# A transformer layer on 8 cores: x of token group 1 loaded behind the value weights, group 0 in a sequence of its own, threshold and query-weight loads moved

## Chip, cores, metric

One Trainium2 chip, 8 cores. Each core runs the same program on its own data. The metric is the device time of the slowest core in microseconds (us).

## What is computed

```python
xn = layernorm(x)                      # x: 2 x 8192 x 1024
Q, K = rope(xn @ Wq + bq, xn @ Wk + bk);  V = xn @ Wv + bv
s = softmax_causal(Q K^T / 8) V @ Wo + bo          # 16 heads of 64
Wt = sign(W) * min(round(|W| / (mean|W| + 1e-6)), 1)   # for W_fc and W_proj
g = silu(layernorm(gelu(xn @ Wt_fc.T)) @ Wt_proj.T)    # hidden size 4096
return x + s * g
```

Both FFN matrices are made ternary by a threshold, half the mean of the absolute values of the whole matrix. So all of W_fc and W_proj (32 pieces of 128 x 1024 each, 512 KB) is read once for the sums and once more to be used.

## The kernel before

Cores 0 to 3 have batch 0, cores 4 to 7 batch 1. Each core computes K and V of all 8192 tokens of its batch and the rest for its own 2048 tokens. The stages follow one another: the KV stage (16 token groups of 512), the query stage (16 parts), the first FFN product (32 hidden chunks), then attention with the second FFN product and the output projection as side work.

**A KV group** g has four blocks of 128 tokens. SyncE loads x (`load_x`, L364, 512 KB per block) into `xt`, which has one buffer per block; so the load of a block of group g waits until that block of group g−1 is normalised. VectorE takes statistics (`stats`, L967 and L974), ScalarE makes the reciprocal deviations of all four blocks at once (`rstd`, L829 and L832), VectorE normalises (`normalise`, L982), TensorE transposes (`transpose_x`, L539), ScalarE copies out (`copy_x`, L839). TensorE then makes four key parts (`project_k`, L554, 256 columns of Wk each) and four value parts (`project_v`, L586, all of Wv for one block), 16 matmuls each. ScalarE copies a key part with its bias (`copy_qk`, L847) and a value part (`copy_v`, L857). VectorE rotates a key part (`rotate`, L993 to L1004): three products, the difference into `kr`, its square into `sq`. There are two `kr` buffers, and SyncE stores them to K_dram (`store_k`, L375). So rotation n waits until store n−2 has landed:

```python
        def rotate_k(g, p):
            n = 4 * g + p
            if n >= 2:
                e.wait_ge(q_ko[n % 2], 16 * (n // 2))
```

TensorE sums the squares per head (`norms`, L601), with `ind_sb`, which SyncE loads. Two key buffers `kab` and the two banks of a key part are used in turn: a key part starts when the copies of the one before are done.

**Who orders what.** Each engine has one program, written out by hand, and runs it in order. TensorE in a group: key part 0, norms, value part 0, key part 1, transpose 0 of the next group, value part 1, transpose 1, key part 2, norms, transpose 2, value part 2, transpose 3, key part 3, value part 3. ScalarE and VectorE follow the same order, with the absolute sums (`gabs`, L864) between ScalarE's copies: two before the copy of key part 2, one before that of part 3, one at the end. Statistics of group g+2 lie behind rotations 2 and 3 of group g, those of group 1 behind rotation 0 of group 0.

**SyncE's queue** starts with x of group 0, bk, the rope table of group 0, x of group 1, the table of group 1, `ind` and five small constants. Then, in each group: store K 0, x blocks 0 and 1 of group g+2, store K 1, store V 0, x blocks 2 and 3, store K 2, store K 3, the table of group g+2, store V 1. In the query stage it loads two FFN weights and the first K and V.

**POOL's queue** (transfers that cast f32 to bf16 among them) starts with quarter 0 of Wk, all of Wv, quarters 1 to 3 of Wk. Then, in each group: the copy of the core's own columns (L478, when the group's x is transposed), in group 2 all of Wq (2,048 KB), and four threshold pieces (`load_g`, L473), two buffers `gt`, each waiting for the absolute sum two before it.

**Thresholds.** After 64 sums VectorE adds both halves of `gsum` (L1075), TensorE spreads them over the partitions in the query stage (L639), VectorE makes `thr` (L1099, L1102). `ternary_fc` needs column 0 and 2, `ternary_proj` 1 and 3. In the query stage ScalarE has only the 16 copies of the query parts (L570) to do, VectorE 16 rotations, two `ternary_fc` and the maxima.

Of the kernel before, what the change touches and what calls it, by code (L numbers as in the profile page):

```python
# [11 lines left out]
ALU = mybir.AluOpType  # L12
AXX = mybir.AxisListType.X

D = 1024
HP = 8
FF = 4096
HCN = FF // 128
SEQ = 8192
NG = SEQ // 512  # L20
OWN = SEQ // 4
LN_EPS = 1e-5
ABS_EPS = 1e-6

NSLOT = 5
NP = 6

# [80 lines left out]
def build():  # L108
# [7 lines left out]
    Wq_p = inp("Wq_p", [D, D])  # L116
# [31 lines left out]
    ones_f = sb("ones_f", [128, 128])  # L148
# [210 lines left out]
    def sync_program(e):  # L359
# [25 lines left out]
            load_x(0, sub)  # L385
        e.dma_start(out=bkc[:], in_=bk_c).then_inc(q_bk, 16)
        load_tab(0)
        for sub in range(4):
            load_x(1, sub)
        load_tab(1)  # L390
# [61 lines left out]
    def gpsimd_program(e):  # L452
# [23 lines left out]
        for g in range(NG):  # L476
            e.wait_ge(s_xev, 4 * (g + 1))
            e.tensor_copy(out=xoT3[:, :, 128 * g:128 * (g + 1)].rearrange("p f (s i) -> p f s i", s=4),  # L478
                          in_=xnT[g % 2][:].rearrange("p (f s t) -> p f s t", f=8, s=4)[:, :, :, 0:32]).then_inc(s_xo, 1)
            if g == 2:  # L480
                e.dma_start(out=wsv(Wq_sb), in_=wv(Wq_p)).then_inc(q_wq, 16)
            for j in range(4 * g, 4 * g + 4):
                load_g(j)
        q_over(e)

        def load_wp(hc):
# [43 lines left out]
    def tensor_program(e):  # L530
# [27 lines left out]
        def project_q(s, p):  # L558
            u = NK + 4 * s + p
            banks = (kA, kB) if u % 2 == 0 else (v0[:], v1[:])  # L560
            if u == NK:
                e.wait_ge(s_xo, NG)
                e.wait_ge(q_wq, 16)
            if u == NK + 1:
                e.wait_ge(s_vev, 8 * NG)
            e.wait_ge(s_kev, 2 * u if u == NK else 2 * (u - 1))
            for ab in range(2):
                for fc in range(8):
                    c = fc * D + 256 * p + 128 * ab
                    mm = e.matmul(banks[ab], Wq_sb[:, c:c + 128], xoT3[:, fc, 512 * s:512 * (s + 1)],  # L570
                                  start=(fc == 0), stop=(fc == 7))
                if ab == 0 and u >= NK + 3 and p in (1, 3):
                    if s and p == 3:
                        e.wait_ge(s_uq, 2 * s)
                    norms(u - 3, qu)
            mm.then_inc(s_k, 1)
# [27 lines left out]

        for sub in range(4):
            transpose_x(0, sub)
        for g in range(NG):
            more = g + 1 < NG
            project_k(g, 0)
            if g:  # L610
                norms(4 * g - 2, ku)
            project_v(g, 0)
            project_k(g, 1)
            if more:
                transpose_x(g + 1, 0)
            project_v(g, 1)
            if more:
                transpose_x(g + 1, 1)
            project_k(g, 2)
            if g:  # L620
                e.wait_ge(s_uk, 2 * g)
            norms(4 * g, ku)
            if more:
                transpose_x(g + 1, 2)
            project_v(g, 2)
            if more:
                transpose_x(g + 1, 3)
            project_k(g, 3)
            project_v(g, 3)
        for s in range(4):  # L630
            for p in range(4):
                u = NK + 4 * s + p
                project_q(s, p)
                if u == NK:
                    norms(NK - 2, ku)
                if s == 1 and p == 0:
                    e.wait_ge(s_gd, 1)
                    e.wait_ge(s_uk, 2 * NG)
                    e.matmul(pb[2][:, 0:2], ones_f[:], gs2[:], start=True, stop=True).then_inc(s_gp, 1)  # L639

        def sums(hc):
            e.wait_ge(s_hsq, hc + 1)
# [18 lines left out]
        for hc in range(HCN):  # L661
            e.wait_ge(s_tern, hc + 1)
            for tt in range(4):
                n = 4 * hc + tt
                if n == 0:
                    e.wait_ge(s_kev, 2 * NU)
                if n >= 2:
                    e.wait_ge(s_gelu, n - 1)
                for fc in range(8):
                    mm = e.matmul(pb[n % 2][:], wft[hc % 3][:, fc * 128:(fc + 1) * 128],  # L670
                                  xoT3[:, fc, 512 * tt:512 * (tt + 1)], start=(fc == 0), stop=(fc == 7))
                mm.then_inc(s_f, 1)
                if n == 1:
                    norms(NU - 2, qu)
            if hc == 0:
                e.wait_ge(s_bd, 2)
                e.matmul(psS[0][:, 0:128], ones_f[:], dg[:], start=True, stop=True).then_inc(s_bp, 1)
            if hc:
                sums(hc - 1)
                column_sums(hc - 1)  # L680
# [139 lines left out]
    def scalar_program(e):  # L820
# [46 lines left out]
        for sub in range(4):  # L867
            copy_x(0, sub)
        e.wait_ge(q_bk, 16)
        for g in range(NG):  # L870
            more = g + 1 < NG
            copy_qk(4 * g, 0, (kA, kB), bkc)
            if more:
# [5 lines left out]
            copy_v(g, 1)  # L879
            if more:  # L880
                copy_x(g + 1, 1)
            gabs(4 * g)
            gabs(4 * g + 1)
            copy_qk(4 * g + 2, 2, (kA, kB), bkc)
            if more:
                copy_x(g + 1, 2)
            copy_v(g, 2)
            if more:
                copy_x(g + 1, 3)
            gabs(4 * g + 2)  # L890
            copy_qk(4 * g + 3, 3, (kA, kB), bkc)
            copy_v(g, 3)
            gabs(4 * g + 3)
        for s in range(4):
            for p in range(4):
                u = NK + 4 * s + p
                if u == NK:
                    e.wait_ge(q_const, 16 * 5)
                copy_qk(u, p, (kA, kB) if u % 2 == 0 else (v0[:], v1[:]), bqc)
        def scale_h(hc):  # L900
            e.wait_ge(s_gelu, 4 * (hc + 1))
            if hc >= 2:
# [54 lines left out]
    def vector_program(e):  # L957
# [93 lines left out]
        stats(0, range(4))  # L1051
        for sub in range(4):
            normalise(0, sub)
        for g in range(NG):
            more = g + 1 < NG
            rotate_k(g, 0)
            if g == 0:
                stats(1, range(4))
            if more:
                normalise(g + 1, 0)  # L1060
                normalise(g + 1, 1)
# [9 lines left out]
            rotate_k(g, 3)  # L1071
            if g + 2 < NG:
                stats(g + 2, (2, 3))
        e.wait_ge(s_gabs, 64)
        e.reduce_sum(gs2[:], gsum[:].rearrange("p (w j) -> p w j", w=2), axis=AXX).then_inc(s_gd, 1)  # L1075
        w6 = wb6[:].rearrange("p (c w k) -> p w c k", w=2, k=3)
        res = wbr[:].rearrange("p (w c) -> p w c", w=2)
        e.wait_ge(q_const, 16 * 5)
# [11 lines left out]
        for s in range(4):  # L1090
            for p in range(4):
# [4 lines left out]
                    max_q(s - 1)  # L1096
                if s == 1 and p == 1:
                    e.wait_ge(s_gp, 1)
                    e.tensor_scalar(out=thr[:, 0:2], in0=pb[2][:, 0:2], scalar1=0.5 / (D * FF), scalar2=0.5 * ABS_EPS,  # L1099
                                    op0=ALU.mult, op1=ALU.add).then_inc(s_gd, 1)  # L1100
                    e.wait_ge(s_gd, 2)
                    e.tensor_scalar_mul(thr[:, 2:4], thr[:, 0:2], -1.0).then_inc(s_gd, 1)  # L1102
                if s == 2 and p == 1:
                    kv_over(e)
                    e.wait_ge(s_gd, 3)
                    ternary_fc(0)
                if s == 2 and p == 3:
                    ternary_fc(1)
        max_q(3)
        e.wait_ge(s_uk, 2 * NG)  # L1110
        e.wait_ge(s_uq, 8)
# [5 lines left out]
        for hc in range(HCN):  # L1117
            if hc + 2 < HCN:
                ternary_fc(hc + 2)
            if hc == 0:  # L1120
                e.wait_ge(s_bp, 1)
                for k in range(2):
                    mx = e.reduce_max(bias8[:, 4 * k:4 * k + 4].rearrange("p (a b) -> p a b", b=2),
                                      psS[0][:, 0:128].rearrange("p (b k x) -> p k x b", b=2, k=2)[:, k, 0:4, :]
                                      .rearrange("p (a h) b -> p a b h", h=2), axis=AXX)
                mx.then_inc(s_bd, 1)
                q_over(e)
            ternary_proj(hc)
            e.wait_ge(s_gelu, 4 * (hc + 1))
# [281 lines left out]
```

## Time and profile before

| | us |
|---|---|
| median of 3 runs (lowest, highest) | 2001.8 (1998.2, 2005.0) |
| the profiled execution, its own time | 2005.3 |
| its span on the slowest core (core 5) | 2003.8 |
| spans of the 8 cores | 1995.6 to 2003.8 |
| granted TensorE clock, mean | 0.987 to 0.989 |

Of core 5's span, the KV stage ends at 536 us, the query stage at 600. Rows of the profile name a line of the kernel, an engine, an operation and the tiles: `PE psS L554` is a key part on TensorE, `PEld` its weight loads, DVE is VectorE, ACT ScalarE, POOL GpSimd, SPq and POOLq the queues from which transfers are issued. Idle time in brackets is what the engine waited ahead of the row, with what ended the wait. A transfer's time to landing runs from its issue to its completion.

### The profile page before, as it was taken

Reading aid. Unit: us, or ns where it says so; the run is one execution under the profiler, and the core shown is the slowest. Engines: PE = TensorE matmul, PEld = TensorE weight load, DVE = VectorE, ACT = ScalarE, POOL = GpSimd, SP = SyncE. Lnnn points to the kernel's source line nnn. Section 1 sums busy time; section 2 is a strip of 40 time slices with the busy share of each in tenths; the row PEclk is TensorE's granted clock in tenths of the full one; section 3 lists DMA queues with packets and bytes.
Section 4 is the critical chain, followed back from the end, with each engine's and each line's share of the span. In section 5 each row is a group of like instructions: output and inputs, shape, how many; then the busy total and the mean of one; then the engine's idle time right before and its main releaser. Section 6 shows DMA issues by size and latency. Waiting matters only on the chain.

```text
span 2003.8 us, 45522 instructions; the slowest of 8 cores (1995.6 to 2003.8 us)
## 1 busy us (share of the span) xinstructions
PE 1899.3 (95%) x16068; PEld 719.8 (36%) x16068; DVE 1043.4 (52%) x2054; ACT 1526.0 (76%) x1768; POOL 120.0 (6%) x178
## 2 busy tenths in 40 slices
PE   3989999999999999989999999999999999999995
PEld 1434444444434444433333333333332223332222
DVE  3565666666488888735675743323341333231225
ACT  1545565565435555589999999999999999999992
POOL 1101010110000000010000000000000000000000
PEclk8999999999999999989999999999999999999998
DMA  9998888877545666582333333333332333333222
GB/s 223 246 246 227 241 230 252 253 228 228 171 116 180 207 206 200 175 175 80 117 107 107 107 110 103 107 96 117 116 97 89 113 117 96 96 116 109 64 85 64
DMA packets 153635, 301.38 MB, mean 150 GB/s; under 512 B 16580, under 2 KB 69828, under 8 KB 150856
## 3 DMA queue, kind: packets, MB, share of 16 engines
q1 hardware_dynamic: 123208, 205.66, 35.4%
q0 software_dynamic: 30208, 92.81, 16.7%
q8 instruction: 137, 2.24, 0.5%
q14 instruction: 82, 0.67, 0.1%
HBM read 248.07 MB, written 58.74 MB: 153 GB/s over the span
## 4 chain that ended last, share of the span: by engine, by line
PE 70%; ACT 14%; DMA 8%; issue 5%; DVE 2%; ACTq 0%; DVEq 0%; SPq 0%; POOL 0%; POOLq 0%
ACT Pb L944 12%; PE psS L703 12%; PE pb L670 11%; PE pb L726 10%; PE pb L772 9%; PE psS L554 8%; PE pb L586 8%; DMA gt<-WfT 5%; PE pb L739 4%; PE pb L755 2%; PE psS L539 1%; PE psS L570 1%; DMA Vr<-V_dram 1%; PE pb L647 1%; PE pb L570 1%
## 5 line engine op out<-in xcount | busy, mean ns | idle before, releaser
L944 ACT ACTIVATE Pb<-psS,bias 128x1024 bf16<-128x1024 f32 (+1 forms) x1056 | 1071.1, 1119 | 29.4 <-PE psS L705 27.3
L703 PE MATMUL psS<-Q_sb,Kr 64*128 64x512 bf16 (+11 forms) x1280 | 403.7, 343 | 30.2 <-ACT Pb L944 25.5
L705 PE MATMUL psS<-Q_sb,Kr 64*128 64x512 bf16 (+11 forms) x1280 | 407.2, 346 | 0.0
L726 PE MATMUL pb<-Pb,Vr 128*32 128x512 bf16 (+12 forms) x5120 | 326.7, 345 | 3.0 <-DVE ua L1168 3.0
L772 PE MATMUL pb<-Tp,hcol 128*128 128x512 fp8e4 x1024 | 299.8, 384 | 0.1
L703 PEld LDWEIGHTS psS<-Q_sb,Kr 64*128 64x128 bf16 x1280 | 103.4, 93 | 448.3 <-issue 447.8
L586 PE MATMUL pb<-Wv_sb,xnT 128*128 128x512 bf16 x1024 | 233.7, 382 | 14.6 <-DMA Wv_sb<-Wv 14.6
L554 PE MATMUL psS<-xnT,Wk_sb 128*128 128x512 bf16 x1024 | 235.0, 383 | 11.7 <-ACT kab L847 10.4
L1278 DVE TENSOR_TENSOR Pb<-Pb,masks 128x128 bf16<-128x128 bf16 (+1 forms) x288 | 60.3, 215 | 337.2 <-ACT Pb L944 335.6
L670 PE MATMUL pb<-xoT,wft 128*128 128x512 bf16 x1024 | 226.3, 379 | 1.6 <-ACT kab L847 1.6
L739 PE MATMUL pb<-Pb,ones_b 128*32 128x512 bf16 (+13 forms) x2560 | 209.7, 340 | 0.9 <-issue 0.9
L914 ACT ACTIVATE hb<-pb 128x512 bf16<-128x512 f32 x128 | 76.2, 596 | 113.3 <-PE pb L670 113.3
L993 DVE TENSOR_TENSOR pa<-kab,tab 128x1024 bf16<-128x1024 bf16 x80 | 55.4, 692 | 191.1 <-ACT kab L847 189.2
L554 PEld LDWEIGHTS psS<-xnT,Wk_sb 128*128 128x128 bf16 x1024 | 99.2, 99 | 129.8 <-issue 20.2
L857 ACT CAST Vst<-pb 128x512 bf16<-128x512 f32 x128 | 68.8, 591 | 101.0 <-PE pb L586 101.0
L586 PEld LDWEIGHTS pb<-Wv_sb,xnT 128*128 128x128 bf16 x1024 | 98.0, 98 | 130.0 <-issue 21.5
L670 PEld LDWEIGHTS pb<-xoT,wft 128*128 128x128 fp8e4 x1024 | 97.6, 98 | 115.5 <-issue 2.4
L847 ACT ACTIVATE kab<-psS,bkc 128x512 bf16<-128x512 f32 x128 | 80.7, 681 | 71.4 <-PE psS L554 71.4
L726 PEld LDWEIGHTS pb<-Pb,Vr 128*32 128x32 bf16 x5120 | 87.2, 95 | 128.8 <-issue 114.9
L1178 DVE RECIPROCAL ua<-ua 128x128 f32<-128x128 f32 x128 | 116.9, 934 | 3.3
L772 PEld LDWEIGHTS pb<-Tp,hcol 128*128 128x128 bf16 x1024 | 67.3, 98 | 118.6 <-issue 98.8
L864 ACT ACTIVATE gjunk<-gt 128x1024 bf16<-128x1024 f32 x64 | 68.4, 1068 | 48.9 <-DMA gt<-WfT 35.7
(121 smaller groups left out, 1717.1 us busy)
## 6 DMA issues: line engine op xcount, KB each, us to landing
Kr<-K_dram SPq DMA_DIRECT2D x160, 256.0 KB, 2.9
Vr<-V_dram SPq DMA_DIRECT2D x160, 256.0 KB, 3.6
xt<-x_kv SPq DMA_DIRECT2D x64, 512.0 KB, 7.8
tab<-tabk SPq DMA_DIRECT2D x16, 1024.0 KB, 9.3
gt<-WfT POOLq DMA_DIRECT2D x32, 512.0 KB, 9.5
K_dram<-kr SPq DMA_DIRECT2D x64, 256.0 KB, 5.6
V_dram<-Vst SPq DMA_DIRECT2D x32, 512.0 KB, 8.4
gt<-WpT POOLq DMA_DIRECT2D x32, 512.0 KB, 7.9
```

The costliest lines, as they stand in the source:

```text
L554: mm = e.matmul(bank, Wk_sb[:, c:c + 128], xnT[g % 2][:, fc * 512:(fc + 1) * 512], start=(fc == 0), stop=(fc == 7))
L586: mm = e.matmul(bank[:], xnT[g % 2][:, fc * 512 + sub * 128:fc * 512 + (sub + 1) * 128], Wv_sb[:, fc * D + 512 * half:fc * D + 512 * (half ...
L670: mm = e.matmul(pb[n % 2][:], wft[hc % 3][:, fc * 128:(fc + 1) * 128], xoT3[:, fc, 512 * tt:512 * (tt + 1)], start=(fc == 0), stop=(fc == 7))
L703: e.matmul(b[:, off:off + width], Kr[0:64, k0:k0 + 128], Q_sb[0:64, qc + q0:qc + q0 + width], start=True, stop=True, skip_group_check=True)
L705: mm = e.matmul(b[:, 512 + off:512 + off + width], Kr[64:128, k0:k0 + 128], Q_sb[64:128, qc + q0:qc + q0 + width], start=True, stop=True, ...
L726: e.matmul(cv[c:c + 32, q0:q0 + width], Vr[:, v0_ + c:v0_ + c + 32], P[:, 512 * h + off:512 * h + off + width], start=first, stop=last, ti ...
L739: mm = e.matmul(cs[c:c + 32, q0:q0 + width], ones_b[:, 0:32], P[:, 512 * h + off:512 * h + off + width], start=(i < 2 and p == 0), stop=(n ...
L772: mm = e.matmul(side[half][:], hcol[tc % 2][:, hc * 128:(hc + 1) * 128], Tp[:, hc * D + half * 512:hc * D + (half + 1) * 512], start=(hc = ...
L847: e.activation(out=kab[u % 2][:, 512 * ab:512 * (ab + 1)], in_=banks[ab], func=AF.Identity, bias=bias[:, 2 * p + ab:2 * p + ab + 1]).then_ ...
L914: e.activation(out=hb[hc % 2][:, 512 * tt:512 * (tt + 1)], in_=pb[n % 2][:], func=AF.Gelu).then_inc(s_gelu, 1)
L944: e.activation(out=Pb[n % NP][:].rearrange("p (h t) -> p h t", h=2)[:, :, 0:w], in_=psS[n % 2][:].rearrange("p (h t) -> p h t", h=2)[:, :, ...
L1178: e.reciprocal(out=ua[:, c], in_=ua[:, c]).then_inc(s_nr, 1)
```

## The change

- SyncE waits for Wv (`q_wv`) before it issues x of group 1; all that follows in its queue waits with it.
- Group 0 has its own order on TensorE, ScalarE and VectorE. Transposes of group 1 come after value part 2 and at the end, statistics of group 1 after rotations 1 and 2, the reciprocal deviations after the copy of key part 3, two normalisations before and two after rotation 3. The statistics of group 2 move from group 0 to group 1, behind rotation 0.
- Groups 0 to 3 load and sum one threshold piece each, groups 4 to 15 four; the other 12 are summed in the query stage, behind the copies of 12 of its 16 parts.
- Wq is loaded in 8 parts of 256 KB, one in each of groups 4 to 11.
- The threshold is made in two halves: W_fc's in the query stage as before, W_proj's after it, ahead of the first `ternary_proj`.

```diff
+GABS_KV = [1] * 4 + [4] * 12
+GABS_Q = [0, 1, 1, 1] * 4
@@ SyncE
         load_tab(0)
+        e.wait_ge(q_wv, 16)
         for sub in range(4):
             load_x(1, sub)
@@ POOL
-            if g == 2:
-                e.dma_start(out=wsv(Wq_sb), in_=wv(Wq_p)).then_inc(q_wq, 16)
-            for j in range(4 * g, 4 * g + 4):
+            if 4 <= g < 12:
+                e.dma_start(out=Wq_sb[:, (g - 4) * D:(g - 3) * D], in_=Wq_p[128 * (g - 4):128 * (g - 3), :]).then_inc(q_wq, 16)
+            for j in range(sum(GABS_KV[:g]), sum(GABS_KV[:g + 1])):
                 load_g(j)
+        for j in range(sum(GABS_KV), 64):
+            load_g(j)
         q_over(e)
@@ TensorE
-        for g in range(NG):
+        project_k(0, 0)
+        project_v(0, 0)
+        project_k(0, 1)
+        project_v(0, 1)
+        project_k(0, 2)
+        norms(0, ku)
+        project_k(0, 3)
+        project_v(0, 2)
+        transpose_x(1, 0)
+        transpose_x(1, 1)
+        project_v(0, 3)
+        transpose_x(1, 2)
+        transpose_x(1, 3)
+        for g in range(1, NG):
...
-                    e.matmul(pb[2][:, 0:2], ones_f[:], gs2[:], start=True, stop=True).then_inc(s_gp, 1)
+                    e.matmul(pb[2][:, 0:1], ones_f[:], gs2[:, 0:1], start=True, stop=True).then_inc(s_gp, 1)
...
+                e.wait_ge(s_gd, 4)
+                e.matmul(psS[0][:, 512:513], ones_f[:], gs2[:, 1:2], start=True, stop=True).then_inc(s_gp, 1)
@@ ScalarE
-        for g in range(NG):
+        copy_qk(0, 0, (kA, kB), bkc)
+        copy_v(0, 0)
+        copy_qk(1, 1, (kA, kB), bkc)
+        copy_v(0, 1)
+        copy_qk(2, 2, (kA, kB), bkc)
+        copy_qk(3, 3, (kA, kB), bkc)
+        rstd(1)
+        copy_v(0, 2)
+        copy_x(1, 0)
+        copy_x(1, 1)
+        copy_v(0, 3)
+        copy_x(1, 2)
+        copy_x(1, 3)
+        gabs(0)
+        for g in range(1, NG):
...
-            gabs(4 * g)
-            gabs(4 * g + 1)
+            j = sum(GABS_KV[:g])
+            for i in range(max(GABS_KV[g] - 2, 0)):
+                gabs(j + i)
...
-            gabs(4 * g + 2)
+            if GABS_KV[g] > 1:
+                gabs(j + GABS_KV[g] - 2)
...
-            gabs(4 * g + 3)
+            gabs(j + GABS_KV[g] - 1)
...
                 copy_qk(u, p, (kA, kB) if u % 2 == 0 else (v0[:], v1[:]), bqc)
+                for j in range(GABS_Q[u - NK]):
+                    gabs(sum(GABS_KV) + sum(GABS_Q[:u - NK]) + j)
@@ VectorE
-        for g in range(NG):
+        rotate_k(0, 0)
+        rotate_k(0, 1)
+        stats(1, (0, 1))
+        rotate_k(0, 2)
+        stats(1, (2, 3))
+        normalise(1, 0)
+        normalise(1, 1)
+        rotate_k(0, 3)
+        normalise(1, 2)
+        normalise(1, 3)
+        for g in range(1, NG):
             more = g + 1 < NG
             rotate_k(g, 0)
-            if g == 0:
-                stats(1, range(4))
+            if g == 1:
+                stats(2, range(4))
...
-        e.wait_ge(s_gabs, 64)
-        e.reduce_sum(gs2[:], gsum[:].rearrange("p (w j) -> p w j", w=2), axis=AXX).then_inc(s_gd, 1)
+        e.wait_ge(s_gabs, 32)
+        e.reduce_sum(gs2[:, 0:1], gsum[:, 0:32], axis=AXX).then_inc(s_gd, 1)
...
+        e.wait_ge(s_gabs, 64)
+        e.wait_ge(s_gp, 1)
+        e.reduce_sum(gs2[:, 1:2], gsum[:, 32:64], axis=AXX).then_inc(s_gd, 1)
         max_q(3)
...
+                e.wait_ge(s_gp, 2)
+                e.tensor_scalar(out=thr[:, 1:2], in0=psS[0][:, 512:513], scalar1=0.5 / (D * FF), scalar2=0.5 * ABS_EPS,
+                                op0=ALU.mult, op1=ALU.add).then_inc(s_gd, 1)
+                e.wait_ge(s_gd, 5)
+                e.tensor_scalar_mul(thr[:, 3:4], thr[:, 1:2], -1.0).then_inc(s_gd, 1)
+                e.wait_ge(s_gd, 6)
```

## Rows read from the trace of the kernel before

**Rows 1.** The page: the profiled span.
```profile
span 2003.8 us, 45522 instructions; the slowest of 8 cores (1995.6 to 2003.8 us)
```

**Rows 2.** Waits of TensorE, 0 to 620 us: us in total, times, longest.
```profile
PE pb L586 <- DMA Wv_sb<-Wv: 14.6, 1, 14.6
PE psS L554 <- ACT kab L847: 10.4, 7, 3.8
```

**Rows 3.** TensorE in order of time: start, us, instruction, count, idle before.
```profile
22.15 5.50 PE L554 MATMUL psS<-xnT,Wk_sb 128*128 128x512 bf16 x16 [1.35 <-ACT xnT L839]
...
42.27 5.68 PE L586 MATMUL pb<-Wv_sb,xnT 128*128 128x512 bf16 x16 [14.62 <-DMA Wv_sb<-Wv]
...
71.48 3.61 PE L554 MATMUL psS<-xnT,Wk_sb 128*128 128x512 bf16 x16 [0.59 <-ACT kab L847]
...
101.76 3.62 PE L554 MATMUL psS<-xnT,Wk_sb 128*128 128x512 bf16 x16
...
127.24 3.61 PE L554 MATMUL psS<-xnT,Wk_sb 128*128 128x512 bf16 x16 [1.94 <-ACT kab L847]
...
138.13 5.30 PE L554 MATMUL psS<-xnT,Wk_sb 128*128 128x512 bf16 x16 [3.82 <-ACT kab L847]
...
172.01 3.61 PE L554 MATMUL psS<-xnT,Wk_sb 128*128 128x512 bf16 x16 [1.75 <-ACT kab L847]
```

**Rows 4.** ScalarE in order of time: the longest wait for a threshold piece.
```profile
135.68 1.06 ACT L864 ACTIVATE gjunk<-gt 128x1024 bf16<-128x1024 f32 x1 [5.79 <-DMA gt<-WfT]
```

**Rows 5.** DMA queues at 6:8, 18:20, 22:24 (two rows), 50:52 us: packets, MB, share.
```profile
q1 hardware_dynamic: 134, 0.50, 95.4%
...
q0 software_dynamic: 187, 0.37, 112.0%
...
q0 software_dynamic: 91, 0.19, 60.5%
q1 hardware_dynamic: 90, 0.33, 47.4%
...
q0 software_dynamic: 607, 0.31, 124.2%
```

**Rows 6.** DMA issues at 2.1 and 3.1 us: count, KB, us to landing.
```profile
Wk_sb<-Wk_p POOLq DMA_DIRECT2D x1, 512.0 KB, 16.5
...
Wv_sb<-Wv POOLq DMA_DIRECT2D x1, 2048.0 KB, 39.0
```

**Rows 7.** VectorE and ScalarE in order of time, 31 to 57 us.
```profile
31.99 5.05 DVE L967 BATCH_NORM_STATS2 bst<-xt 128x6 f32<-128x512 f32 x8
...
38.28 1.53 DVE L982 TENSOR_SCALAR xnb<-xt,mv,rst 128x1024 bf16<-128x1024 f32 x2 [0.92 <-ACT rst L832]
...
51.50 1.27 ACT L847 ACTIVATE kab<-psS,bkc 128x512 bf16<-128x512 f32 x2 [2.38 <-PE psS L554]
...
55.20 0.69 DVE L1004 TENSOR_TENSOR sq<-kr 128x1024 bf16<-128x1024 bf16 x1
...
56.35 1.03 ACT L839 COPY xnT<-psS 128x1024 bf16<-128x1024 bf16 x1
```

**Rows 8.** DMA issues of the page; last, L375's landings from 50 to 200 us.
```profile
xt<-x_kv SPq DMA_DIRECT2D x64, 512.0 KB, 7.8
...
gt<-WfT POOLq DMA_DIRECT2D x32, 512.0 KB, 9.5
K_dram<-kr SPq DMA_DIRECT2D x64, 256.0 KB, 5.6
...
DMA to landing us min/median/max: 3.0/7.4/16.5
```

**Rows 9.** Windows of query and FFN stage; landings of L489 from 600 to 860 us.
```profile
538.00:600.00 62.00, 57.59 (x284) 24.60 (x282) 50.88 (x99) 21.08 (x34) 0.00 (x0) 1.00 0.49 139
606.00:850.00 244.00, 243.12 (x1513) 105.84 (x1514) 200.00 (x222) 132.10 (x160) 16.39 (x31) 1.00 0.64 199
...
DMA to landing us min/median/max: 3.8/4.3/6.3
```

The columns of the windows are: stretch, its length, busy us (and instructions) of PE, PEld, DVE, ACT and POOL, granted clock, DMA share, GB/s.

More of the change, by code:

```diff
@@ L562, in project_q @@
                 e.wait_ge(s_xo, NG)
-                e.wait_ge(q_wq, 16)
+                e.wait_ge(q_wq, 16 * 8)
             if u == NK + 1:
@@ L1098, in vector_program @@
                     e.wait_ge(s_gp, 1)
-                    e.tensor_scalar(out=thr[:, 0:2], in0=pb[2][:, 0:2], scalar1=0.5 / (D * FF), scalar2=0.5 * ABS_EPS,
+                    e.tensor_scalar(out=thr[:, 0:1], in0=pb[2][:, 0:1], scalar1=0.5 / (D * FF), scalar2=0.5 * ABS_EPS,
                                     op0=ALU.mult, op1=ALU.add).then_inc(s_gd, 1)
                     e.wait_ge(s_gd, 2)
-                    e.tensor_scalar_mul(thr[:, 2:4], thr[:, 0:2], -1.0).then_inc(s_gd, 1)
+                    e.tensor_scalar_mul(thr[:, 2:3], thr[:, 0:1], -1.0).then_inc(s_gd, 1)
                 if s == 2 and p == 1:
```

## The prediction

> **What bounds the kernel now.** I read the page first, then who TensorE waits for, then its order of time in the first 175 us, then the DMA queues in short stretches. The page gives a span of 2003.8 us on the slowest core [rows 1]; in this part TensorE works without a pause wherever nothing holds it, so only stretches in which it stands still can give time. The view of waits up to 620 us has two of them that this change aims at [rows 2]: 14.6 us for the value weights, and 10.4 us in seven waits for ScalarE's copies of K. The order of time places them. Key part 0 of group 0 starts at 22.15, the first value product only at 42.27, group 1 at 71.48, group 2 at 101.76 and group 4 at 172.01 [rows 3]. Group 1 takes 101.76 − 71.48 = 30.28 us, an undisturbed group; groups 2 and 3 take 70.25 together, 9.7 more than two such. The row at 138.13 also says what a stop costs beyond its length: after 3.82 us of waiting, sixteen matmuls take 5.30 us, against 3.62 for the same form at 101.76, with the weight loads at half pace; after 1.94 us of waiting they take 3.61 [rows 3]. I call that a cold part and count 1.7 us. What holds the copies is an absolute sum queued ahead of them on ScalarE: at 135.68 it had waited 5.79 us for its 512 KB threshold piece [rows 4]. Four such pieces per group go through a transfer path that is full in this part.
>
> **Value weights earlier: what it gives by itself.** x of group 1 and the table behind it now wait on SyncE until the value weights (Wv) have landed. Wv is 2,048 KB in 1,024 packets on POOL's queue. With x beside it that queue moved 91 packets in 2 us, alone 187 [rows 5]. The first quarter of Wk lands at 2.1 + 16.5 = 18.6 us [rows 6], as before; from there 1,024 / 187 × 2 = 11.0 us, so Wv lands at 29.6 instead of 3.1 + 39.0 = 42.1. The packet rows reach both ways: with the shared pace throughout it would be 41, so no loss; not under 28. TensorE finishes key part 0 at 27.65, and the first value product starts at 29.6, 12.7 us earlier.
>
> **What is late next.** Wk quarters 1 to 3 stand behind Wv in POOL's queue and now run beside x of group 1. Alone, a quarter of 1,024 packets moves at 607 per 2 us (3.4 us) and x's 512 packets of 4 KB at 134 per 2 us (7.6 us) [rows 5]. The row with both queues active has 91 and 90 packets: they alternate. So quarter 1 is in only when nearly all of x is: 29.6 + 7.6 + 3.4 = 40.6. A table of 1 MB adds 4.2 (at the 0.25 MB/us of x), six small loads of 768 packets half a quarter's time, 1.7 by estimate, and quarter 2 itself 3.4: quarter 2 is in at 49.9, quarter 3 about 53.
>
> The new order then runs: part 1 at 40.6, cold, to 45.9; value part 1 to 49.4; part 2 from 49.9 to 53.4. From the start of its copy on ScalarE to the end of its square on VectorE it takes 4.39 (51.50 to 55.89 in [rows 7]): 57.8. The two last statistics of group 1 follow, because the sequence puts them behind that rotation; the eight half rows take 5.05 and the path from their start to the first normalisation 6.29 [rows 7], so half of them take 6.3 − 2.5 = 3.8: 61.6. Normalising two blocks is 1.53: 63.1.
>
> Here is **the step on which my forecast rests**. SyncE's queue is in order: store 0 of K, two loads of x for group 2, store 1. Both loads wait until the first two blocks of group 1 are normalised, so store 1 of K can't be issued before 63.1. Rotation 3 waits until that store has left its buffer. Issue about 0.5, landing 5.6 by the median of all 64 [rows 8]: 69.2. The stores issued from 50 to 200 us bound it, 3.0 to 16.5, with a median of 7.4 [rows 8]; I take 5.6, as the path is emptier then than it is now in that stretch. The Trainium skill's DMA: Bandwidth & Descriptors (Anatomy of one DMA — SWDGE (gpsimd) path) puts a transfer at 2.0 us plus its bytes over 436 GB/s: 2.6 us for such a store by that estimate, which would make the sum 3.0 us lower; none in the stretch read here landed so early. Rotation 3 takes 4.39 − 1.4 of copy = 3.0 and ends at 72.2, two blocks are normalised by 73.7, the last transposed (0.6) and copied out (1.03, [rows 7]) by 75.4. Group 1 starts at 75.4, against 71.48 before: **3.9 us later**, although the first value product came 12.7 earlier. Had only TensorE and the weights bound it, it would start near 69 (49.9, four parts of 3.5, four transposes, and three copies behind the last value part).
>
> **Group 1.** TensorE has stood still for over 3 us ahead of its first part, so this part is cold: 1.7. The statistics of group 2 now all stand between rotation 0 of group 1 and the normalisation that feeds the first transpose. From the start of the part: 5.3, copy and rotation 4.4, statistics to normalisation 6.3, one block 0.8: 16.8 us. TensorE reaches the transpose after 5.3 + 0.3 + 3.45 + 3.45 = 12.5. It waits 4.3 and the next part is cold again, 1.7. x of group 2 (issued from 73 on, landing 7.8 by [rows 8]) is in by 82, before it is asked for. Sum of the new stops: 3.9 + 1.7 + 4.3 + 1.7 = **11.6 us lost**; by the ends of the store, 9 to 22, and with no cold parts and quarter 1 straight behind Wv some 4.
>
> **Fewer threshold pieces.** Groups 0 to 3 take one each, loaded a whole group ahead and summed at its end, so no copy stands behind a late one; 12 pieces and the 2 MB query load leave this part. **9.7 us gained** in groups 2 and 3; at worst a stop like the 1.9 at 127.24 stays (7.8). From group 4 the order is as before, and a 256 KB part of Wq lies ahead of four pieces on POOL's queue; it is issued right after the copy of x, when the piece for which ScalarE waits is on its way or in: nothing, and at most its own 1 to 2 us once, at the first such part.
>
> **Query stage.** Twelve sums of about 1.25 us (1.06 of it the row in [rows 4]) lie behind twelve copies of 1.27, on an engine that is busy for 21.1 of 62 us [rows 9]; a query part takes TensorE 3.6, so they fit. The third piece of each four parts has two parts less a sum, 2 × 3.7 − 1.25 = 6.2 us, from the sum that frees its buffer; with that cover gone ScalarE waits with the next copy behind it, VectorE and then TensorE after that. Between 3.8 and 9.5 us for such a load [rows 8, 9], I take 4.3, that of the same pieces right after, under a VectorE as busy (82%): 0, at worst 10. The split of the threshold removes a wait for 64 sums behind which VectorE had time anyway, and adds five small instructions of 0.2 us: the first ternary projection weight isn't in until later, so 0, at most 0.6.
>
> **The sum.** −9.7 + 11.6 = +1.9, about +2. The profiled execution took 2005.3 with a span of 2003.8, so 2007 in its terms; the median of the three runs shown is 2001.8, so 2003.5. About 0.3% or 6 us is what a measurement of this kernel can tell from no change.
>
> **The rivals.** *The start is kept.* If stores land in 3 us, alternation is looser and VectorE's chain ends before TensorE asks, group 1 starts near 69 and loses nothing: −9.7 − 2.5 = −12.2, 1989.6. For it: the short landings of an emptier path; against it: the statistics, which no load speeds up. Partly true, with half of group 1's two stops (6.0) left, it is 1993. Chance together 0.30.
>
> *A store behind its loads.* If store 1 of K lands in 12 to 14 us instead of 5.6 (it is queued behind 1 MB of x, and Wk or threshold packets share each engine), each us past 5.6 is one lost; from 10 on the kernel is slower by over 6: 2011. The maximum of the 64 landings, 16.5, allows it; a path with little else queued then speaks against. Chance 0.11.
>
> *Threshold pieces in the query stage* land late. Four times a piece comes after 9.5 instead of 6.2 us; less 1.1 of slack on ScalarE each that is 8.8, with one cold part 10: 2013. For it: VectorE is busy 50.9 of 62 us there and K and V loads begin in it. Against it: in the FFN stage the same kind of load lands in 4.3 with VectorE busy 200.0 of 244 us [rows 9]. The Trainium skill's SBUF — State Buffer (SBUF: two separate sides) says that a transfer issued by GpSimd waits for its descriptors while VectorE holds the port pair that both share; by it these loads would be late, and the row just named speaks against that here. Chance 0.07.
>
> *Wv comes no earlier*, the queue being its own limit. Then everything of the new order starts from 42: 2010 or more. The 187 against 91 packets speak against it: 0.04.
>
> The forecast itself, gain given back to within 6 us either way, has 0.48. **Chances**: faster by over 0.3% 0.30, within 0.45, slower 0.25 (0.22 from three rivals, 0.03 from the forecast's own edge). The range takes the likeliest with its bounds, the partial gain and the first rival's near end: 1990 to 2011; the likeliest one's own is 1997 to 2008.
>
> **What would show it.** Right: first value product near 30; key part 1 near 40; VectorE's rotation 3 waiting for K_dram; group 1 from 73 to 77; TensorE waiting about 4 us for xnb at the first transpose in group 1; no wait of gjunk in groups 1 to 3; groups 2 and 3 at 30.3 each. Wrong: group 1 before 70, no wait for xnb in it, or gjunk waiting over 2 us per load after the KV stage.

## The result and the profile after

The changed kernel takes 2007.5 us (median of 13 runs) against 2000.9 for the kernel before (13 runs, taken beside it): ratio 1.0039, 95% interval 1.0027 to 1.0052. That is 6.6 us more by the medians, 7.8 by the ratio; 2003.5 was forecast. The ratio is the number to go by, since it leaves out the slow executions, such as one of the 13 after, in which the cores of one die were granted a clock of 0.81. The profiled execution is one of the longer ones, 2014.7 us, with core 5 the slowest again:

```profile
span 2013.1 us, 45543 instructions; the slowest of 8 cores (1999.9 to 2013.1 us)
```

Waits of TensorE on core 5 up to 640 us (us in total, times, longest), the answer to [rows 2]:

```profile
PE psS L544 <- DVE xnb L1020: 27.3, 3, 16.3
PE psS L559 <- ACT kab L867: 8.9, 6, 2.9
PE pb L591 <- DMA Wv_sb<-Wv: 5.8, 1, 5.8
PE pb L606 <- DMA ind_sb<-ind: 4.7, 1, 4.7
```

The wait for Wv went from 14.6 to 5.8 us. In its place stand 11.0 us for normalised x (27.3 less the 16.3 at the very start, which the kernel before has too) and 4.7 for `ind_sb`. TensorE, VectorE and SyncE's queue on core 5 in order of time show where; the line numbers have moved (key part L559, value part L591, transpose L544, norms L606, normalisation L1020, rotation L1031 to L1042, store of K L377):

```profile
31.24 4.99 PE L591 MATMUL pb<-Wv_sb,xnT 128*128 128x512 bf16 x16 [5.83 <-DMA Wv_sb<-Wv]
...
36.07 3.62 PE L559 MATMUL psS<-xnT,Wk_sb 128*128 128x512 bf16 x16
...
51.38 0.62 PE L606 MATMUL pb<-sq,ind_sb 128*32 128x512 bf16 x4 [4.74 <-DMA ind_sb<-ind]
52.80 6.33 PE L559 MATMUL psS<-xnT,Wk_sb 128*128 128x512 bf16 x16 [0.80 <-DMA Wk_sb<-Wk_p]
54.45 0.69 DVE L1031 TENSOR_TENSOR pa<-kab,tab 128x1024 bf16<-128x1024 bf16 x1 [7.58 <-DMA K_dram<-kr]
...
61.21 1.53 DVE L1020 TENSOR_SCALAR xnb<-xt,mv,rst 128x1024 bf16<-128x1024 f32 x2 [1.03 <-ACT rst L852]
...
63.23 0.38 SPq L377 DMA_DIRECT2D K_dram<-kr  x1
...
70.56 0.69 DVE L1031 TENSOR_TENSOR pa<-kab,tab 128x1024 bf16<-128x1024 bf16 x1 [7.82 <-DMA K_dram<-kr]
...
74.56 1.86 PE L544 MATMUL psS<-identb,xnb 128*128 128x128 bf16 x16 [6.63 <-DVE xnb L1020]
...
77.84 5.58 PE L559 MATMUL psS<-xnT,Wk_sb 128*128 128x512 bf16 x16 [1.42 <-ACT xnT L859]
...
95.16 0.73 PE L544 MATMUL psS<-identb,xnb 128*128 128x128 bf16 x8 [4.39 <-DVE xnb L1020]
```

Read with [rows 3]: the first value product comes 11 us earlier, group 1 (77.84) 6.4 us later. Store 1 of K is issued at 63.23, and rotation 3 waits for it until 70.56. In group 1 TensorE waits 4.39 us at the first transpose.

A single core is not the kernel, so here are the starts by all 8 cores of the two profiled executions (medians, us):

| start of | group 1 | group 2 | group 4 | query stage | FFN |
|---|---|---|---|---|---|
| before | 72.8 | 104.0 | 170.8 | 533.3 | 598.5 |
| after | 77.2 | 115.9 | 176.5 | 540.0 | 605.6 |
| difference | +4.4 | +11.9 | +5.7 | +6.7 | +7.1 |

So the start loses 11.9 us by group 2, the threshold pieces give back 6.2 in groups 2 and 3, and the stretch from group 4 to the FFN, to which a 256 KB part of Wq in each of groups 4 to 11 and 12 sums in the query stage were added, loses about 1.4.

### The profile page after: what moved, and what is told of

Read it like the earlier page. It is cut to its first block, busy times and chain, and to the rows that moved or that the text cites. A ratio compares the mean times of both kernels' runs of the same rounds, so it can differ in the third digit from the quotient of the medians.

```text
span 2013.1 us, 45543 instructions; the slowest of 8 cores (1999.9 to 2013.1 us)
## 1 busy us (share of the span) xinstructions
PE 1902.0 (94%) x16070; PEld 720.4 (36%) x16070; DVE 1043.7 (52%) x2057; ACT 1523.8 (76%) x1768; POOL 122.4 (6%) x185
## 3 DMA queue, kind: packets, MB, share of 16 engines
q0 software_dynamic: 30320, 92.81, 16.5%
## 4 chain that ended last, share of the span: by engine, by line
PE 71%; ACT 14%; DMA 6%; issue 5%; DVE 2%; ACTq 0%; POOL 0%; DVEq 0%; POOLq 0%; SPq 0%
ACT Pb L982 12%; PE psS L723 12%; PE pb L688 11%; PE pb L746 10%; PE pb L792 9%; PE psS L559 9%; PE pb L591 9%; PE pb L759 4%; DMA gt<-WfT 3%; DMA Wk_sb<-Wk_p 2%; PE pb L775 2%; PE psS L544 1%; PE pb L575 1%; PE psS L575 1%; PE pb L665 1%
## 5 line engine op out<-in xcount | busy, mean ns | idle before, releaser
L723 PEld LDWEIGHTS psS<-Q_sb,Kr 64*128 64x128 bf16 x1280 | 103.4, 93 | 445.6 <-issue 445.2
L559 PE MATMUL psS<-xnT,Wk_sb 128*128 128x512 bf16 x1024 | 237.9, 386 | 12.4 <-ACT kab L867 8.9
L591 PE MATMUL pb<-Wv_sb,xnT 128*128 128x512 bf16 x1024 | 235.0, 383 | 6.2 <-DMA Wv_sb<-Wv 5.8
L1031 DVE TENSOR_TENSOR pa<-kab,tab 128x1024 bf16<-128x1024 bf16 x80 | 55.4, 692 | 205.6 <-ACT kab L867 188.5
L559 PEld LDWEIGHTS psS<-xnT,Wk_sb 128*128 128x128 bf16 x1024 | 99.9, 99 | 133.1 <-issue 24.8
L591 PEld LDWEIGHTS pb<-Wv_sb,xnT 128*128 128x128 bf16 x1024 | 98.5, 99 | 123.1 <-issue 16.2
L725 PEld LDWEIGHTS psS<-Q_sb,Kr 64*128 64x128 bf16 x1280 | 102.6, 93 | 0.1
## 6 DMA issues: line engine op xcount, KB each, us to landing
gt<-WfT POOLq DMA_DIRECT2D x32, 512.0 KB, 10.3
```

The lines of the kernel that those rows point to most:

```text
L559: mm = e.matmul(bank, Wk_sb[:, c:c + 128], xnT[g % 2][:, fc * 512:(fc + 1) * 512], start=(fc == 0), stop=(fc == 7))
L591: mm = e.matmul(bank[:], xnT[g % 2][:, fc * 512 + sub * 128:fc * 512 + (sub + 1) * 128], Wv_sb[:, fc * D + 512 * half:fc * D + 512 * (half ...
L723: e.matmul(b[:, off:off + width], Kr[0:64, k0:k0 + 128], Q_sb[0:64, qc + q0:qc + q0 + width], start=True, stop=True, skip_group_check=True)
L725: mm = e.matmul(b[:, 512 + off:512 + off + width], Kr[64:128, k0:k0 + 128], Q_sb[64:128, qc + q0:qc + q0 + width], start=True, stop=True, ...
```

## The experiments

All ratios below are to the kernel before on the same chip, five rounds each, and the starts of groups are medians of the 8 cores of one profiled execution. The runs were made on several chips; what that does to a comparison of two ratios is measured at the end of this section. TensorE's new sequence without the wait for Wv wasn't run by itself.

**The halves apart.** Only the moved pieces. Against the changed kernel the wait is taken out, and the own sequences of group 0 go back into the loop on TensorE, ScalarE and VectorE, the first of which is shown:

```diff
@@ SyncE
-        e.wait_ge(q_wv, 16)
@@ TensorE
-        project_k(0, 0)
-        project_v(0, 0)
...
-        transpose_x(1, 3)
-        for g in range(1, NG):
+        for g in range(NG):
```

> The kernel before with only the threshold pieces and the query weights moved; group 0 keeps its old order and x of group 1 doesn't wait for Wv. Theory (this half gains, the new start loses more): no wait of TensorE for ScalarE's copies in groups 1 to 3, 6 us less on a typical core in groups 2 and 3 (9.7 on the slowest of the profile before), the 15 us wait for Wv stays; 0.3% faster than before, 1993 to 1997. Rival 1 (the pieces only move their stops to later groups and to the query stage): same time as before, with new gjunk waits behind group 4 that add up to 6 us. Rival 2 (the moved pieces are what makes the changed kernel slower): 2004 or more.

Measured: 0.9959 (0.9945 to 0.9973), 1991.8 us. Group 1 starts at 70.4, group 2 at 100.7, group 4 at 161.3 (medians): groups 2 and 3 take 60.6, two undisturbed ones. From there to the query stage it takes 363.0 us, before 362.5, after 363.5: on the median core the pieces don't take their stops along. On single cores they do in part: groups 4 to 11 took 242.3 us on three cores, eight undisturbed groups, and 244.5 to 245.4 on four. The theory holds, rival 2 falls, and rival 1 falls for the time, which is 8.2 us shorter.

Only the new start, with pieces and query weights where they were. Wq is loaded whole in group 2 again, and in group 0's own sequence the sums of pieces 0 and 1 stand ahead of the copy of key part 3, those of 2 and 3 at its end:

```diff
-GABS_KV = [1] * 4 + [4] * 12
-GABS_Q = [0, 1, 1, 1] * 4
+GABS_KV = [4] * 16
+GABS_Q = [0] * 16
...
         copy_qk(2, 2, (kA, kB), bkc)
+        gabs(0)
+        gabs(1)
         copy_qk(3, 3, (kA, kB), bkc)
```

> The changed kernel with the threshold pieces and the query weights where they were before (four pieces per group from group 0 on, Wq whole in group 2); the new start stays. Theory: the new start by itself loses 10 to 12 us at the start of group 2, and the gabs stops of groups 2 and 3 come back (6 to 10): 0.6% slower than before, 2011 to 2018. Rival (the start is harmless, the moved pieces cost): within 0.3% of before.

Measured: 1.0078 (1.0061 to 1.0095), 2015.8 us; group 1 at 79.3, group 2 at 117.9, group 4 at 182.8. The theory holds, the rival falls. The halves add up: −0.41% and +0.78% make +0.37%, and the whole is +0.39%.

**The store behind two loads.** One line of SyncE moved:

```diff
             store_k(g, 0)
+            if g == 0:
+                store_k(0, 1)
...
-            store_k(g, 1)
+            if g:
+                store_k(g, 1)
```

> The changed kernel with one line of SyncE moved: store 1 of K in group 0 is issued ahead of the two loads of x for group 2. Theory: rotation 3 no longer waits 7.8 us for K_dram, TensorE's 6.6 us wait for xnb at the third transpose of group 1 goes, and group 1 starts at 70 to 72 instead of 77.8; group 1 keeps its 4.4 us stop; 5 to 8 us faster than the changed kernel, about the time of before. Rival (the statistics or the transfers set that point, the store is hidden behind them): group 1 still starts at 76 or later.

Measured: 1.0007 (0.9998 to 1.0017), 0.32% less than the changed kernel's ratio. Group 1 starts at 70.2 instead of 77.2. In the order of time of its slowest core (1) the wait of 6.6 us at 74.56 is gone:

```profile
67.39 1.09 PE L547 MATMUL psS<-identb,xnb 128*128 128x128 bf16 x16
...
70.81 5.30 PE L562 MATMUL psS<-xnT,Wk_sb 128*128 128x512 bf16 x16 [2.33 <-ACT xnT L862]
...
78.07 0.69 DVE L1034 TENSOR_TENSOR pa<-kab,tab 128x1024 bf16<-128x1024 bf16 x1 [10.45 <-DMA K_dram<-kr]
...
88.22 1.01 PE L547 MATMUL psS<-identb,xnb 128*128 128x128 bf16 x8 [4.77 <-DVE xnb L1023]
```

The rival falls. A 4.8 us stop in group 1 stays, as the theory said.

**The statistics of group 2.** On VectorE:

```diff
-            rotate_k(g, 0)
             if g == 1:
                 stats(2, range(4))
+            rotate_k(g, 0)
```

> The changed kernel with the four statistics of group 2 ahead of rotation 0 of group 1 on VectorE instead of behind it. Theory: VectorE has 10 us of idle time there and x of group 2 is in by about 82, so the 4.4 us wait for xnb at the first transpose in group 1 goes, and the cold part behind it: group 1 takes 33 us instead of 38.5, 5 to 6 us faster than the changed kernel. Rival (x of group 2 comes too late, since its loads wait for the normalisation of group 1): the statistics hold rotation 0 up instead, and the stop is as long or longer.

Measured: 1.0009 (0.9999 to 1.0018). Group 1 starts at 77.3 as in the changed kernel and takes 32.6 instead of 38.7 us; no wait for xnb is left in it. So the order of the statistics alone was worth 0.30% by the two ratios, and 6.1 us by the starts. The rival falls.

**What the prediction had left out.** The small loads (`ind_sb` and the five constants) and store 0 go ahead of x of group 1 on SyncE: the loads before the wait for Wv, the store right behind it. In the diff x moves instead, which is the same:

```diff
-        e.wait_ge(q_wv, 16)
-        for sub in range(4):
-            load_x(1, sub)
-        load_tab(1)
...
+        e.wait_ge(q_wv, 16)
+        store_k(0, 0)
+        for sub in range(4):
+            load_x(1, sub)
+        load_tab(1)
...
-            store_k(g, 0)
+            if g:
+                store_k(g, 0)
```

> The changed kernel with six small loads (ind and five constants) issued before SyncE waits for Wv, and store 0 of K of group 0 issued right after that wait, ahead of x of group 1. Theory (what my prediction left out, ind and store 0 queued behind 3 MB, is worth the 2.5 us by which it missed the start of group 1, or more): no wait for ind_sb at the first norms (4.7 us in the changed kernel), rotation 2 not held by K_dram (7.6 us), group 1 starts at 72 to 75 instead of 77.2, 2 to 5 us faster than the changed kernel. Rival (quarter 3 of Wk, in at 52.8, sets the point anyway): group 1 starts within 1 us of 77.2.

Measured: 1.0034 (1.0018 to 1.0050); group 1 at 78.0, within 1 us of 77.2. The theory falls, and the rival is right. The waits for `ind_sb` and for store 0 are gone, and one for quarter 3 of Wk has come at the same place (slowest core, 6):

```profile
53.97 5.21 PE L561 MATMUL psS<-xnT,Wk_sb 128*128 128x512 bf16 x16 [4.74 <-DMA Wk_sb<-Wk_p]
```

The three waits covered each other: quarter 3 landed at 53.6 here (core 6) and at 52.4 in the changed kernel (core 5).

**All three moves together.**

> The changed kernel with all three moves: small loads and store 0 ahead, store 1 ahead, statistics of group 2 ahead of rotation 0. Theory (the moves remove separate stops and add up, as each alone gave 6 to 7 us for two of them): group 1 starts at 66 to 69, takes 31 to 34 us, group 4 starts at 158 to 162, and the time is 1987 to 1992, no slower than the kernel with only the pieces moved (1991.8). Rival (the stops cover each other, x of group 2 now comes too late for statistics ahead of the rotation): 1995 or more.

Measured: 0.9984 (0.9967 to 1.0001), 2002.0 us by the median where the kernel before took 2004.3. Group 1 at 72.7, where 66 to 69 was expected, taking 32.0 as expected; group 4 at 165.3, where 158 to 162 was. The theory falls: the ratio is 0.55% below that of the changed kernel, but not below that of the pieces alone. The rival's time came, and its first half with it, that stops cover each other. Key part 3 now starts at 55.5, 6.4 us after it could (slowest core, 3):

```profile
55.50 6.01 PE L564 MATMUL psS<-xnT,Wk_sb 128*128 128x512 bf16 x16 [6.41 <-DMA Wk_sb<-Wk_p]
```

and behind it, in the sequence that the change wrote, stand the deviations of group 1, its normalisation and all its transposes, though the last block of its x had landed at 51.4.

**The wait for Wv in the old sequence**, first with the old pieces (one line added to the kernel before), then with the moved ones:

```diff
         load_tab(0)
+        e.wait_ge(q_wv, 16)
         for sub in range(4):
             load_x(1, sub)
```

> The kernel before with one line more: SyncE waits for Wv before x of group 1; old sequences, old pieces. Theory (Wv early is a gain, the sequence written for it is what loses): the first value product at 31 instead of 42, the transpose behind key part 1 waits about 5 us for x of group 1, group 1 starts at 67 to 71 against 72.8, time 2 to 6 us less than before. Rival (x of group 1 late costs what Wv early gives, and the new sequence was needed): the same as before or slower.

> The kernel before with the pieces moved and the wait for Wv, without the new sequences. Theory: the gain of the pieces (8.2 us) and that of the wait add up: group 1 starts at 65 to 68, no stop in it, time 1985 to 1990, faster than both kernels and than the pieces alone. Rival (without its own sequence group 0 stalls on x of group 1 as long as it did on Wv): 1991 to 1993, no gain over the pieces alone.

Measured: 0.9995 (0.9974 to 1.0015) and 0.9961 (0.9949 to 0.9974). Group 1 starts at 72.3 and 71.5, where 72.8 and 70.4 were without the wait. The theory of a gain falls, and the rivals hold: in the old sequence the first transpose waits for x of group 1. On the slowest core of the second (1) these are the two waits:

```profile
32.29 6.14 PE L591 MATMUL pb<-Wv_sb,xnT 128*128 128x512 bf16 x16 [3.70 <-DMA Wv_sb<-Wv]
...
50.52 1.01 PE L544 MATMUL psS<-identb,xnb 128*128 128x128 bf16 x8 [8.63 <-DVE xnb L993]
51.33 5.19 PE L591 MATMUL pb<-Wv_sb,xnT 128*128 128x512 bf16 x16
```

3.70 and 8.63 us of waiting and one more cold part behind it (5.19 against 3.62) make 13.9, and on the slowest core of the pieces alone the one wait for Wv was 14.0.

**Key part 3 last.** The three moves, and group 0 ordered by when its data come:

```diff
@@ TensorE
         norms(0, ku)
-        project_k(0, 3)
         project_v(0, 2)
...
         transpose_x(1, 3)
+        project_k(0, 3)
@@ ScalarE
-        copy_qk(3, 3, (kA, kB), bkc)
         rstd(1)
...
         copy_x(1, 3)
+        copy_qk(3, 3, (kA, kB), bkc)
@@ VectorE
         rotate_k(0, 1)
-        stats(1, (0, 1))
-        rotate_k(0, 2)
-        stats(1, (2, 3))
+        stats(1, range(4))
         normalise(1, 0)
         normalise(1, 1)
-        rotate_k(0, 3)
+        rotate_k(0, 2)
         normalise(1, 2)
         normalise(1, 3)
+        rotate_k(0, 3)
```

> The kernel with the three moves, and in the sequence of group 0 key part 3 behind everything else (the reciprocal deviations right after the copy of key part 2, two normalisations ahead of rotation 2 and two behind it). Theory (what sets the start of group 1 in every version so far is quarter 3 of Wk, in at 52 to 55, with the chain part 3, copy, deviations, normalisation, store, transposes behind it): TensorE has work without that quarter until about 55, group 1 starts at 61 to 64 instead of 72.7, group 4 at 152 to 156, ratio to the kernel before 0.991 to 0.994, below that of the pieces alone. Rival (the transfers of x, not the order, limit group 0): group 1 at 68 or later and no gain over the pieces alone.

> As the kernel with key part 3 last, and SyncE also waits for quarter 3 of Wk before it issues x of group 2. Theory A (x of group 2 beside quarter 3 holds it up by 3 to 5 us): quarter 3 in at 52 to 53, group 1 starts 1 to 4 us earlier than without the wait. Theory B (x of group 2 is late then): a new wait for xnb in group 1, the same time or up to 5 us more.

> The kernel with only the pieces moved once more, beside the two above on one chip: ratio 0.996 as before (0.9945 to 0.9973). If it comes out at another ratio here, comparisons between calls are worth no more than that difference.

Measured on one chip: 0.9948 (0.9934 to 0.9962) with key part 3 last, 0.9957 (0.9942 to 0.9972) with the further wait, 0.9982 (0.9971 to 0.9993) for the pieces alone. Group 1 starts at 65.7, 65.8 and 70.8, group 4 at 158.0, 158.1 and 161.6. The first two ratios lie below the third with intervals that don't meet, on one chip. The slowest core (2) of the first:

```profile
49.86 3.63 PE L596 MATMUL pb<-Wv_sb,xnT 128*128 128x512 bf16 x16
54.25 0.61 PE L549 MATMUL psS<-identb,xnb 128*128 128x128 bf16 x8 [0.76 <-DVE xnb L1025]
...
59.85 3.62 PE L564 MATMUL psS<-xnT,Wk_sb 128*128 128x512 bf16 x16
65.32 3.61 PE L564 MATMUL psS<-xnT,Wk_sb 128*128 128x512 bf16 x16 [1.86 <-ACT kab L872]
```

TensorE has no wait over 2 us in it once Wv is there, and key part 3 finds its quarter in place: it starts at 59.85, and quarter 3 had landed at 54.4. In the version before it TensorE stood ready for this part at 49.1 (55.50 less the wait of 6.41), and its order gave it nothing else to do. This version beats the kernel before by 0.52% and, by the two ratios, the changed one by 0.91%. The rival falls. The theory has the direction and overstates the size: group 1 came 1.7 us later than its upper end, group 4 2 us, and 0.9948 is above its 0.991 to 0.994. The further wait changes nothing: quarter 3 landed at 54.7 to 55.8 with it and at 54.4 to 55.8 without on the 8 cores, where theory A wanted 52 to 53. Even without the wait x of group 2 is issued only at 54.07 (core 2), so it was hardly ever beside quarter 3. Theory A falls; of theory B the time came and the new wait for xnb didn't. The pieces alone came out at 0.9959 on one chip and 0.9982 on another, with intervals that barely overlap (to 0.9973, from 0.9971): across chips a ratio is good to about 0.2%. The 0.32% and 0.30% above are differences of ratios from different chips and not much larger than that; the 7.0 us at the start of group 1 and the 6.1 us in it, which point the same way, are the firmer evidence.

## Why the prediction came out as it did

The forecast was +2 us, within 0.3%, with a range of 1990 to 2011. The measured 2007.5 lies in the range, but +0.39% is outside the likeliest outcome: I gave 0.45 to no change within 0.3%, and 0.25 to slower, most of it for rivals that didn't bring it about. The mechanism of the start came as forecast in its main steps; two of its steps were wrong (when quarter 1 of Wk lands, and who waits behind the moved loads), and a size.

- **Wv at 29.6**: 31.2 (core 5), right in kind and 1.6 late. The pace of 187 packets per 2 us was a little high: between 18 and 28 us the queue alone moved 160 to 171, and from the landing of quarter 0 of Wk (17.5) to that of Wv (31.1) it took 13.6 us instead of 11.0. That quarter 0 came 1.1 earlier than taken hid part of it.
- **Quarter 1 of Wk at 40.6, so a stop of TensorE and a cold key part 1**: wrong. It landed at 4.0 + 30.1 = 34.1, and key part 1 followed at 36.07 without a stop. Here the DMA issues at 3.1 and 4.0 us, and then POOL's queue from 32 to 34 us:

```profile
Wv_sb<-Wv POOLq DMA_DIRECT2D x1, 2048.0 KB, 28.0
...
Wk_sb<-Wk_p POOLq DMA_DIRECT2D x1, 512.0 KB, 30.1
...
q0 software_dynamic: 649, 0.33, 133.6%
```

  The two queues share the pace only when packets of x arrive, and none did in these 2 us, x having been issued from 31.23 on. The sum over the queues held all the same: quarter 3, expected at 53, landed at 52.4 and let its part start at 52.80.
- **The norms and rotation 2**: left out. I had moved x and its table past SyncE's small loads and store 0 without asking who waits for those. `ind_sb` held TensorE 4.74 us, store 0 VectorE 7.58. By the run with both ahead this cost nothing by itself, as quarter 3 came no sooner. That the omission did no harm to the forecast is luck.
- **The first two blocks of group 1 normalised at 63.1**: 62.7, close, for partly other reasons, and so with luck: key part 1 came 4.5 us earlier than the sum had it, and rotation 2 waited for store 0, which the sum left out.
- **Store 1 behind two loads, the step on which it rested**: right, and shown by moving that line alone. Landing was taken as 5.6, it was 7.1 (5.5 to 7.1 on the 8 cores); group 1 was forecast at 75.4 and started at 77.84 on core 5. The DMA issue at 63.2 us:

```profile
K_dram<-kr SPq DMA_DIRECT2D x1, 256.0 KB, 7.1
```

  Both this and the 3.0 to 16.5 of [rows 8] are above the 2.6 us, an estimate, that I worked out from the Trainium skill's DMA: Bandwidth & Descriptors (Anatomy of one DMA — SWDGE (gpsimd) path). Its fit is for a transfer issued from GpSimd, and this store is issued by SyncE; the measured number decides.
- **Group 1 takes 38.0 with a wait of 4.3**: 38.5 with a wait of 4.39, and 6.1 less with the statistics ahead of the rotation. Right.
- **The pieces give 9.7**: the term that was mis-sized. 9.7 is the surplus of groups 2 and 3 on core 5 in one execution. The median of its 8 cores is 170.8 − 104.0 − 60.6 = 6.2, and core 5's own surplus was the largest of the eight. With 6.2 for 9.7 the sum would have been +5.4, and the measured difference is 6.6. That is how it looks on the median core, which lost 11.9 in the start, close to the 11.6 of the sum. On core 5, from whose rows every term was taken, the 9.7 did come: group 2 starts 14.6 us later than before and group 4 only 4.9. There it is the start that was sized too small, 14.6 for 11.6, by 2.4 at the start of group 1 and 0.5 in it. By the run with the pieces alone the whole gain is 8.2 us on one chip and about 4 on another. The removal itself was right: no sum waits for a piece before group 4.
- **From group 4 on, nothing**: about right on the median core, which loses 1 us up to the query stage, and wrong on single ones: TensorE on core 5 of this profile waits 8.9 us in six stops, behind sums that wait for their pieces, as the piece loads of groups 4 to 11 took 10.3 us by the median and 13.1 at most. The longest stop:

```profile
368.43 5.30 PE L559 MATMUL psS<-xnT,Wk_sb 128*128 128x512 bf16 x16 [2.86 <-ACT kab L867]
```

  The six stand ahead of groups 5 to 10. Groups 4 to 11, each with a 256 KB part of Wq, took 242.3 to 253.8 us on the 8 cores; from group 12 to the query stage, with the same four pieces per group and no such part, all 8 took 119.4. In the run with only the new start, where Wq is whole in group 2, groups 4 to 11 took 242.3 on all 8 cores, and the medians of their piece loads were 6.4 to 7.6 us. This points at the parts of Wq but doesn't show it: the kernel before, without them, took up to 245.0, and no run moves them alone. With the pieces alone, which has the same parts, the waits are 2.5 and 2.2 us on the two slowest cores.
- **The query stage, 0**: from its first part to the FFN 65.6 against 65.2 us by the medians above, and 63.7 to 65.9 against 63.7 to 65.6 over the 8 cores. The 14 pieces loaded from 538 to 607 us land in 5.5 by the median:

```profile
DMA to landing us min/median/max: 3.9/5.5/11.5
```

  The loads were a little slower than those of [rows 9], and the mechanism of the rival, a late piece holding the copy behind its sum, is seen once on core 5 in place of four times. ScalarE and then TensorE:

```profile
601.74 1.06 ACT L884 ACTIVATE gjunk<-gt 128x1024 bf16<-128x1024 f32 x1 [5.93 <-DMA gt<-WpT]
...
604.19 3.61 PE L575 MATMUL psS<-xoT,Wq_sb 128*128 128x512 bf16 x16 [1.49 <-ACT kab L867]
```

  It costs 1.5 us there, where 8.8 to 10 was the rival's price. The other rivals didn't come true: the start was not kept, and Wv did come earlier. By the rule of the Trainium skill's SBUF — State Buffer (SBUF: two separate sides) a GpSimd transfer can't get its descriptors written while VectorE holds the shared port pair; whether that had a part in this one late piece no run tests.

## What to carry to other kernels

When a load is put behind another one in an in-order queue, list everything behind it in that queue and who waits for each; then ask which of those waits end together, because removing two of three that end together gives nothing. Order a start-up sequence by when each operand lands: putting the part with the last weights last, with the steps that had stood behind it ahead, brought group 1 from 72.7 to 65.7, as much as taking the one store from behind its two loads (77.2 to 70.2). And take the size of a stop from all cores, not from the slowest one of one profile, which is chosen for having the largest.

## What the runs showed of the hardware

- Stops of TensorE of 1.94 and 1.98 us left the next sixteen matmuls at 3.61 us, one of 2.21 us was followed by 3.61 on one occasion and by 5.25 on the next (core 6 before, at 129 and 138 us), one of 2.75 by 5.04 (core 3 before), of 3.82 by 5.30 (core 5 before). With only the new start, stops of 2.76 and 3.82 us were followed by 3.61 (core 0 at 150, core 2 at 31). The granted clock was 0.68 over the part behind the 3.82 us on core 5 (138.1 to 143.4 us) and 1.00 over the one behind the 1.94. So a stop can cost 1.7 us beyond its length, and its length alone doesn't tell whether it does.
- The very first key part, with the same instructions and a wait of 1.35 us ahead of it, took 5.50 us on core 5 before and 3.61 after; in the execution before, four of the 8 cores took 3.61 or 3.62 and the other four 5.50 to 6.41.
- POOL's queue moved 607 and 649 packets of Wk in 2 us alone, and 130 beside 130 packets of x of the next group (40 to 42 us, core 5 after), a fifth. Which of the two holds depends on when the other queue's first packet arrives: x was issued at 31.23, none of its packets moved before 34, 2 from 34 to 35 and 22 from 35 to 36.
